# Another order of the sixteen chunks in a causal attention stage

**Trace summary.** One profiled execution on the slowest core, in us unless ns is written; L12 is line 12 of the kernel. 1 busy time (PEld: TensorE's weight loads), 2 busy tenths in 40 slices (PEclk: granted clock), 3 DMA queues, 4 the chain that ended last, 5 costly groups with the idle time before them and its releaser, 6 DMA issues. The chain is left out here.

```text
span 937.9 us, 20155 instructions
## 1 busy us (share of the span) xinstructions
PE 841.1 (90%) x7836; PEld 462.3 (49%) x7836; DVE 685.9 (73%) x1416; ACT 573.7 (61%) x1245; POOL 313.6 (33%) x225
## 2 busy tenths in 40 slices
PE   4768899999899999999897799999798699999897
PEld 2335333333333333343396366677655256667655
DVE  6758889999999999995037678776553687776543
ACT  4743474888488888888911276766422377667422
POOL 4410000000000000000023888886241798787131
PEclk9966797999799999999965699999999799999999
DMA  5000000000000000000060011111200011111001
GB/s 180 1 1 2 1 2 1 2 2 1 2 2 1 1 2 2 2 1 4 1 253 1 12 35 37 24 36 36 97 1 0 12 35 35 25 36 36 7 12 35
DMA packets 16642, 22.94 MB, mean 24 GB/s; under 512 B 2810, under 2 KB 10276, under 8 KB 16036
## 3 DMA queue, kind: packets, MB, share of 16 engines
q1 hardware_dynamic: 16548, 21.66, 8.1%
HBM read 12.22 MB, written 1.05 MB: 14 GB/s over the span
## 5 line engine op out<-in xcount | busy, mean ns | idle before, releaser
L678 DVE TENSOR_REDUCE max_part<-ps 128x1 f32<-128x512 f32 (+3 forms) x640 | 342.9, 603 | 24.7 <-PE ps L555 12.0
L634 ACT ACTIVATE probs<-ps 128x512 f32<-128x512 f32 (+3 forms) x640 | 289.4, 548 | 64.5 <-PE ps L571 36.1
L555 PE MATMUL ps<-k_stack,q_stack 48*128 48x512 bf16 (+3 forms) x640 | 166.4, 375 | 5.4 <-ACT probs L634 2.0
L571 PE MATMUL ps<-q_stack,k_stack 50*128 50x512 bf16 (+3 forms) x640 | 165.3, 366 | 6.3 <-DMA q_stack<-max_rows 4.7
L586 PE MATMUL ps<-probs,v_rows 128*32 128x512 f32 (+3 forms) x1280 | 154.1, 554 | 2.6 <-ACT early L640 1.6
L661 POOL CAST max_high<-max_neg 128x16 bf16<-128x16 f32 x16 | 3.1, 197 | 366.6 <-DVE max_neg L685 366.6
L1327 POOL TENSOR_TENSOR norms_l<-norms_l,minus_half 128x16 f32<-128x16 f32 x32 | 93.1, 2910 | 34.2 <-DVE norms_l L1397 33.2
L1005 PE MATMUL ps<-wqkv,h_t 128*128 128x512 f32 x128 | 75.7, 683 | 20.9 <-DVE early L1376 18.1
L555 PEld LDWEIGHTS ps<-k_stack,q_stack 48*128 48x128 bf16 x640 | 49.0, 98 | 91.0 <-DVE max_part L678 43.8
L571 PEld LDWEIGHTS ps<-q_stack,k_stack 50*128 50x128 bf16 x640 | 47.7, 95 | 89.4 <-DVE max_part L678 38.4
L1321 POOL TENSOR_TENSOR early<-early 128x1024 f32<-128x1024 f32 x32 | 75.5, 2359 | 28.9 <-DVE early L1376 28.9
(11 more groups left out here) (120 smaller groups left out, 1407.0 us busy)
## 6 DMA issues: line engine op xcount, KB each, us to landing
v_shifted<-v_l SPq DMA_DIRECT2D x62, 130.0 KB, 2.4
xpos_tab<-in_xpos SPq DMA_DIRECT2D x4, 1024.0 KB, 7.4
early<-in_rope SPq DMA_DIRECT2D x4, 512.0 KB, 8.0
wqkv<-in_wqkv SPq DMA_DIRECT2D x1, 1536.0 KB
x_rows<-in_x SPq DMA_DIRECT2D x4, 256.0 KB, 3.9
q_stack<-max_rows SPq DMA_DIRECT2D x64, 2.0 KB
out<-x_rows SPq DMA_DIRECT2D x4, 256.0 KB, 2.3
w<-in_w SPq DMA_DIRECT2D x1, 682.0 KB
```

What stands on the lines that cost most here:

```text
L555: mm = pe.matmul(dst, qs[own(par), pair, t // TPB, t % TPB * P:(t % TPB + 1) * P], ks[own(par), pair, c, 0:keys], start=True, stop=not diag)
L571: mm = pe.matmul(dst, ks[own_with_max(par), pair, kt // TPB, kt % TPB * P:(kt % TPB + 1) * P], qs[own_with_max(par), pair, q, off:BLK], st ...
L634: act.activation(probs[:, s % DEPTH, j // 2, par, 0:BLK - off], ps[:, plan.slot_bank[plan.score_slot[s][j]], 0:BLK - off], ACT.Exp, scale= ...
L678: dve.tensor_reduce(mpart[:, t % 2, 2 * par + pair % 2, c:c + 1], ps[:, plan.unit_bank[n], 0:width(n)], X_AXIS, ALU.max).then_inc(s_smr, 1)
```

**Starting point.**

| | before |
|---|---|
| time, median | 940.16 us |
| profiled execution, its own time | 939.68 us |
| span of that execution | 937.9 us |
| TensorE busy | 841.1 us, 90% |
| VectorE busy | 685.9 us, 73% |
| ScalarE busy | 573.7 us, 61% |
| VectorE maxima (L678), 640 of them | 342.9 us |
| ScalarE exponentials (L634), 640 of them | 289.4 us |

**Computes.**

```python
# x: (1, 2048, 128), H = 16 heads, Dh = 8
q = (x @ Wq.T).reshape(B, S, H, Dh)
k = (x @ Wk.T).reshape(B, S, H, Dh)
v = (x @ Wv.T).reshape(B, S, H, Dh)
q, k = _rope(q, k)
scores = jnp.einsum('bqhd,bkhd->bhqk', q, k) * scale
causal = jnp.triu(jnp.ones((S, S), dtype=bool), k=1)
scores = jnp.where(causal, -jnp.inf, scores)
attn = jax.nn.softmax(scores, axis=-1)
out = jnp.einsum('bhqk,bkhd->bqhd', attn, v).reshape(B, S, H * Dh)
# out @ Wo.T, added to x; then the feed-forward part
```

**Change tried.** The order in which the chunks are worked is another list; the number of chunks of each size, four, stays. As Plan derives units, steps, the interleaving and the banks from this list, all of these are laid anew. Nothing else in the file changes.

```diff
-ORDER = (0, 0, 1, 1, 2, 2, 2, 3, 2, 3, 3, 1, 3, 1, 0, 0)
+ORDER = (0, 1, 2, 2, 3, 3, 3, 3, 2, 1, 2, 1, 1, 0, 0, 0)
 CHUNKS = [(q, ORDER[:k].count(q)) for k, q in enumerate(ORDER)]
 NC = len(CHUNKS)
```

**Estimate beforehand.** VectorE was taken to bound the causal stage, leaving only ScalarE's rest to change: from 307 us, 150 of work plus 4 handing over plus 6 sharing gives 467 against 471 us, hence 936.5 us in all, range 928 to 945.

**After the run.** Change in run time: +0.9%.

The changed kernel takes 949.87 us (median of 4 runs, 943.64 to 953.26) against 940.22 us before; the ratio is 1.009 with a 95% interval of 1.0062 to 1.0117. A second timing with ten runs gave a median of 946.42 us against 940.04 (ratio 1.0065, 1.0043 to 1.0087). The change makes the kernel slower by 6 to 10 us. The profiled execution of the changed kernel took 943.64 us, span 941.8 us; it is the fastest of its four.

The account below looks back on a forecast made before the run.

Parts of the forecast that it names:

- VectorE sets the pace of the stage and no order takes work from it: Causal stage: VectorE leads at 0.628 us per full maximum against ScalarE's 0.517, finishing the last maxima near 437 us in any order.
- The row maxima of the last chunk of size 3, the largest, would be ready near 307 us: Late causal stage: with 130 us of maxima behind it, the last size 3 is ready near 307 us, before near 403.
- Fewer small chunks at the front would cost nothing: Front of the causal stage: ScalarE's waits for early maxima cost about the same as before, only placed elsewhere.
- ScalarE would need 150 us for all that follows the last size 3, 4 us for handing over and 6 us for sharing TensorE: End of the causal stage: ScalarE's work after 307 us plus both charges ends it at 467 us, against 471 before.
- The strongest way to slower: Long shared stretch: ScalarE held to VectorE's pace, last maxima 4 us later, rest still 35 us: 945 us; slower had chance 0.28.
- The rest of the program is untouched: Everything outside the causal stage: the new order changes nothing there.

**Why the prediction was wrong.**

The forecast was 936.5 us, 928 to 945, with a chance of 0.54 for faster; the kernel became slower, 949.87 us in the first timing and 946.42 in a second, against 940.

**VectorE sets the pace of the stage and no order takes work from it: right.** The last maximum (L678) starts at 436.9 us against 435.8, and VectorE's 512-key maxima take 281.1 us against 281.3.

**The row maxima of the last chunk of size 3, the largest, would be ready near 307 us: right.** ScalarE's copy of its row maxima (L624) starts at 307.7 us.

**Fewer small chunks at the front would cost nothing: right.** Up to 307 us ScalarE has worked 161.55 us against 161.41, counted from 67 us. With the front of the change (0, 1, 2, 2) and the old late part the kernel takes 939.50 us, ratio 1.0001 (0.9990 to 1.0012); with the old front (0, 0, 1, 1, 2, 2) and a late part like that of the change it takes 946.81 us, ratio 1.0071 (1.0045 to 1.0098).

**ScalarE would need 150 us for all that follows the last size 3, 4 us for handing over and 6 us for sharing TensorE: this step failed, in the charge for sharing.** It put the end of the stage at 467 us; the last copy of a result starts at 477.7. From 307 to 479 us ScalarE is busy 104.79 + 39.05 = 143.8 us, so the 150 us hold about 6 us of waiting, and with 4 + 6 the forecast allowed some 16 us without work. Up to the last maximum alone there are 131 - 104.79 = 26.2 us. The forecast took as its measure a stretch in which ScalarE was busy 13.42 of 15 us, and charged 6 us without a working; another of its rows, 400 to 405 us, had 3.96 of 5. Over these 131 us the kernel before already idled 131 - 112.40 = 18.6 us, and the change idles 7.6 us more. With 18.6 us in place of 4 + 6 the sum gives 307 + 150 + 18.6 = 475.6 us, later than the 470.8 of the kernel before. At 307 us both orders leave ScalarE the same work (112.40 + 32.11 = 144.5 us before), so only its idle time could move the end. The idea behind the step was that ScalarE, once it has a backlog, works through it at its own speed. Here it doesn't: it waits again and again for TensorE, whose instructions stand in one fixed order that was laid by a table of costs, the scores for exponentials among those for maxima.

**The main cause of the measured outcome** is therefore this: while VectorE works its last 131 us of maxima, the late order 2, 1, 2, 1, 1, 0, 0, 0 lets ScalarE do 104.8 us of work where the old order lets it do 112.4, VectorE ends at nearly the same time (1.1 us later), and 7 us more are left for ScalarE alone (39.05 us busy against 32.11). The stage ends 6.9 us later, close to the difference of the medians in the larger timing (946.42 - 940.04 = 6.4 us); a second execution of the changed kernel has the same 104.8 us and ends the stage 8.2 us later. The exchange of the front and late parts above shows that it is the late part that does it.

**What makes ScalarE wait there** is read from the traces, and tested in part. All of it is waiting for TensorE, 25.4 us against 18.0: 3.1 us more before exponentials, 1.4 before the copies of row maxima and 2.9 before the copies of results. Of the waits before exponentials, those before short ones (under 512 columns, from diagonal blocks) grew most, from 4.9 to 7.3 us. More small chunks late mean more chunk ends late and more such short steps; between 420 and 430 us ScalarE is busy 5.84 of 10 us with TensorE at 9.82.

Taken instruction by instruction, the increase falls together with one kind of work on TensorE, the product with the values (1.06 us for a step of 512 columns). It runs during 7.9 us of the waits before exponentials in the change, in both of its executions, and during 3.0 us before; and the 2.9 us before copies of results, absent before, are waits for the last such product of a chunk. These are 4.9 + 2.9 = 7.8 us more, as much as the whole increase of 7.4; the waits for other work balance out. One such wait: ScalarE idles from 424.01 to 425.28 us, TensorE is at the product with the values from 423.85 to 424.91, and the scores that ScalarE waits for start at 424.85. The Trainium skill, page "TensorE: Matmul & The Clock Gate", section "Step-by-step: what each phase is for", says that "The MATMULs themselves stay in program order". The trace agrees with it here, where the scores stand behind that product in the program and start as it ends. No run moved this product alone, so this is a reading of the traces and not an experiment.

The mask products are not the reason: without all 1024 of them the two orders take 936.87 and 943.54 us, still 6.7 us apart. A ScalarE that runs ahead in the changed order is possible: with the product with the values in bf16 and its cost in the table lowered, so that all is laid anew, it is busy 121.0 of the 131 us, and the last copy starts 25.9 us after the last maximum, against 34.5 us in the old order with the same edits and 40.8 and 35.0 us in the two kernels without them. With the cheap product but the layout of the change it stays at 42.0 us. The granted clock from 307 to 438 us was 0.95, 0.68 and 0.73 in these three kernels and 1.00 in the two without the edits, so they don't separate the cheaper product, the layout and the clock from each other; which of them lets ScalarE run ahead stays open.

**The strongest way to slower was named, at 945 us:** every chunk keeps ScalarE near VectorE's pace. That is nearest to what happened, but it was joined to maxima that end 4 us later and to an unchanged 35 us from the last maximum to the last copy; the maxima came 1.1 us later and these 35 us grew to 40.8.

**The rest of the program is untouched: right for its work, not for its time in one execution.** Two executions of the changed kernel with nearly the same stage (last copy at 477.7 and 479.0 us) differ by 7.3 us in span. In the 74 us after the stage the granted clock was 0.70 in one and 0.61 in the other. From the last copy to the end they took 464.1 and 470.1 us, and the profiled execution of the kernel before took 467.1; so the first profile of the change shows only 3.9 us of loss in its span (941.8 against 937.9), although its stage ends 6.9 us later. All runs of the changed kernel lie between 941.42 and 953.26 us, and the medians of the two timings 3.4 us apart.

**What to carry to other kernels.**

When two engines are fed by a third in one fixed order, do not take it that an engine with a backlog works it off at its own speed: measure its idle time over the whole shared stretch (18.6 of 131 us here, before the change) and charge at least that, not a part of one good window. Here it was still too little, as the new order idled 26.2 us. Before moving large chunks forward, ask what small ones are left to share the feeding engine at the end, since each brings a chunk end and short steps. Exchanging front and late part of two orders is a cheap way to see which of the two carries a difference.

**What the runs showed of the hardware.**

Less work on TensorE went with more time. With the exponentials and the value rows in bf16 and nothing else changed, the order of the change took 955.07 us, against 946.42 without that edit, and its causal stage ended at 485.8 us, against 477.7. TensorE's time for the product of the two fell from 123.1 to 60.5 us, but the score products for the maxima, which the edit doesn't touch, took 175.2 us in place of 136.9:

```profile
L555 PE MATMUL ps<-k_stack,q_stack 48*128 48x512 bf16 x448 | 136.9, 411 | 2.6 <-ACT probs L634 1.6 <-DVE max_part L678 0.6
...
L556 PE MATMUL ps<-k_stack,q_stack 48*128 48x512 bf16 x448 | 175.2, 516 | 4.9 <-DVE max_part L679 3.1 <-ACT exps_low L635 1.1
```

The granted clock goes with it. From 67 to 307 us it was 0.88 and 0.87 in the two kernels without the edit. In the three with the bf16 product it was lower: in the old order laid anew (961.97 us in all), in the changed order laid anew (940.04 us), and in the changed order with its layout kept (955.07 us):

```profile
67.00:307.00 240.00, 221.00 (x1627) 94.04 (x1627) 211.45 (x430) 154.68 (x339) 5.56 (x27) 0.64 0.01 1
...
67.00:307.00 240.00, 216.94 (x1479) 88.65 (x1479) 214.43 (x419) 153.81 (x326) 4.33 (x21) 0.61 0.00 1
...
67.00:307.00 240.00, 216.59 (x1539) 86.68 (x1537) 221.30 (x434) 162.27 (x339) 4.32 (x21) 0.65 0.01 1
```

These are means of stretches at two levels, 1.2 GHz (0.50) and 2.4 GHz (1.00). From 307 to 438 us the three had 0.68, 0.95 and 0.73, against 1.00, and TensorE completed 895, 1256 and 1054 products. The Trainium skill, page "TensorE: Matmul & The Clock Gate", section "Part 1: The HAM clock gate (the "warmup" mystery)", says that "the default state is throttled, and activity releases the throttle". The traces agree with it in direction, as the kernels with less work for TensorE had the lower clock up to 307 us; that one of them had 0.95 behind it shows that the saving in work alone doesn't decide the clock.

The layers behind the stage pass through a time at the low clock whose length varies from kernel to kernel and from execution to execution, although their code is the same. The 74 us after the stage had a mean clock of 0.63 in the kernel before, 0.70 and 0.61 in the changed one, and the 75 us in the kernel with one small chunk moved had 0.82, whose span was 929.7 us:

```profile
475.00:550.00 75.00, 58.51 (x435) 39.89 (x435) 54.34 (x131) 28.04 (x65) 52.05 (x26) 0.82 0.28 93
```

From the last copy of the stage to the end these four executions took 467.1, 464.1, 470.1 and 457.8 us. That spread is more than the change itself is worth, so one profiled execution must be read by its stages, not by its span.
